# Moving the last head pair's normalisation and half an output projection across the query-block boundary of a fused attention and channel-mix layer

## The chip, the cores and the metric

The kernel runs on one Trainium2 chip, on all 8 cores, each core taking one batch element of shape 4096 x 1024. The cores do not exchange data. The metric is the device time in microseconds (us) of the slowest core.

## The reference

Each core computes, for its own x of 4096 tokens and 1024 channels:

```
h   = LN(LN(x))                      # the first LN plain, the second with gamma and beta
q, k, v = h Wq, h Wk, h Wv           # 16 heads of 64
a   = softmax(q k^T / 8) v           # over all 4096 keys, no mask
x1  = x + LN(a Wo)
xn  = LN(x1)
xr, xk = mixes of xn with xn one token earlier (mu_r, mu_k)
out = x1 + LN( sigmoid(xr W_r^T) * (relu(xk W_k^T)^2 W_v^T) )
```

## The kernel before

The program is raw: each engine has a queue written out by hand. `ph.op` appends an instruction to an engine's queue and `ph.wait` appends a wait on a semaphore; a queue is worked off in the order in which it was written. The work lies in stages: the first layer norms (to about 470 us), the q, k and v projections, attention (about 667 to 3097 us), what is left of the output projection, and the channel mix.

**Attention.** The outer loop `qc` (line 740) runs over 8 blocks of 512 queries. Inside, `pj` (line 752) runs over 8 head pairs, and inside that `kt` (line 758) over 32 tiles of 128 keys. For each `kt`, TensorE makes the scores of both heads (two matmuls, line 776) into one of two halves of `ps_sc`, ScalarE takes their exponential in one instruction of 128x1024 (line 854), and TensorE multiplies an earlier tile's exponentials, that of `kt - 2`, by v (line 842, accumulating in `ps_o`). The scores of tile `kt` wait for the exponential of tile `kt - 2`, since they share a half. So ScalarE has at most two tiles of scores ahead of it.

**The end of a head pair.** The last two products with v (line 869, `tail_mm2`) are held back and put behind the scores of `kt = 0` of the next pair. VectorE then copies `ps_o` to `stage` (line 881). Row 64 holds the softmax sum; its reciprocal is taken on VectorE (line 899, two instructions), or, for the last pair of a block, on ScalarE as a Ln and an Exp (lines 888 and 893). TensorE spreads the reciprocal over 64 partitions (line 910, called `pending` in the code, "the broadcast" here), VectorE multiplies (line 921) and SyncE's queue stores the result to DRAM (line 928). Inside a block the broadcast is put in TensorE's queue at `kt == 8` of the next pair (line 786). For the last pair of a block it is put directly behind that pair's tail (line 939).

**The output projection and layer norm** (the `p3a` steps) of a block run inside the next block, in four tiles of 128 tokens, each made of pieces put in at `kt == 8` of a pair:

- `T_ec(ti, ec)`: 8 matmuls for one half of the columns into `ps_w3` (line 619) and a VectorE copy to `wo3_sb` (line 627). There is one `ps_w3`, so TensorE waits for the previous copy before it begins the next half.
- `Av`: VectorE statistics of `wo3_sb` (line 639). `As`: a small Ln and Exp on ScalarE (lines 650, 653).
- `Bv`: VectorE normalises, adds x and takes statistics again (lines 666, 670, 676, 680). It reads `wo3_sb`. `Bs`: a second small Ln and Exp (lines 687, 690).
- `C`: VectorE writes the normalised tile (line 704), GpSimd's queue stores x1 and xn.
- `stepT` is the load of x (SyncE's queue, line 603), both `T_ec`, and `Av`. `p3a_loads` loads the block's attention result (8 transfers, line 596).

Tiles 0 to 2 of a block have their `stepT` at pairs 1, 3 and 5. Tile 3 (`t3b`, called `e3` in the next block) straddles the block boundary: `T_ec(t3b, 0)` stands ahead of the last tail, then come the tail and the broadcast, then `T_ec(t3b, 1)` and `Av`. Only after these come the scores of the next block. `As` and `Bv` of that tile stand at pair 0, `Bs` and `C` at pair 1.

Of the kernel before, what the change touches and what calls it, by code (L numbers as in the profile page):

```python
# [53 lines left out]
def build_nc(S=4096, D=1024, H=16, dh=64):  # L54
    CT = D // 128
    NT = S // 128
    QC = S // 512
    KT = S // 128
    NP = H // 2
    EC = D // 512  # L60
# [19 lines left out]
    with ExitStack() as top:  # L80
# [483 lines left out]
        pending = [None]  # L564
# [65 lines left out]
        def p3a_T(ti):  # L630
            for ec in range(EC):
                p3a_T_ec(ti, ec)
# [13 lines left out]
        def p3a_As(ti):  # L646
            ppw = ti % 2
            ph.wait("scalar", s_v, a3c[ti])
            ph.op("scalar", lambda e, ppw=ppw:
                  e.activation(rs3_sb[ppw][:, 0:1], mv3_sb[ppw][:, 1:2], AF.Ln, bias=ceps_sb[:]))  # L650
            ph.drain("scalar")
            ph.op("scalar", lambda e, ppw=ppw:
                  e.activation(rs3_sb[ppw][:, 0:1], rs3_sb[ppw][:, 0:1], AF.Exp, scale=-0.5),
                  inc=s_s)
            r3c[ti] = s_s.n
# [65 lines left out]
        def p3a_stepT(ti):  # L721
            p3a_x3load(ti)
            p3a_T(ti)
            p3a_Av(ti)
# [15 lines left out]
        for qc in range(QC):  # L740
# [11 lines left out]
            for pj in range(NP):  # L752
# [5 lines left out]
                for kt in range(KT):  # L758
# [26 lines left out]
                    if kt == min(8, KT - 1):  # L785
                        if pending[0] is not None:
                            pending[0]()
                            pending[0] = None
                        if pj == NPH and qc + 1 < QC:
                            ph.wait("sync", s_sct, sct_half_mark)  # L790
                            qtc_load(qc + 1, 0)
                        if qc >= 1:
                            t0 = 4 * (qc - 1)
                            e3 = t0 - 1
                            if NP >= 8:
                                if pj == 0:
                                    if qc >= 2:
                                        p3a_As(e3)
                                        p3a_Bv(e3)
                                    p3a_loads(qc - 1)  # L800
                                elif pj == 1:
                                    if qc >= 2:
                                        p3a_Bs(e3)
                                        p3a_C(e3)
                                    p3a_stepT(t0)
                                elif pj in (2, 4, 6):
                                    k = pj // 2 - 1
                                    p3a_As(t0 + k)
                                    p3a_Bv(t0 + k)
                                elif pj in (3, 5, 7):  # L810
                                    k = (pj - 3) // 2
                                    p3a_Bs(t0 + k)
                                    p3a_C(t0 + k)
                                    if k < 2:
                                        p3a_stepT(t0 + k + 1)
                            else:
                                if pj == 0:
                                    if qc >= 2:
                                        p3a_As(e3)
                                        p3a_Bv(e3)  # L820
                                    p3a_loads(qc - 1)
                                    if qc >= 2:
                                        p3a_Bs(e3)
                                        p3a_C(e3)
                                    p3a_stepT(t0)
                                else:
                                    p3a_As(t0 + pj - 1)
                                    p3a_Bv(t0 + pj - 1)
                                    p3a_Bs(t0 + pj - 1)
                                    p3a_C(t0 + pj - 1)  # L830
                                    if pj < NP - 1:
                                        p3a_stepT(t0 + pj)
# [98 lines left out]
                attn_iter += 1  # L931
            if qc >= 1:
                t3b = 4 * (qc - 1) + 3
                p3a_x3load(t3b)
                p3a_T_ec(t3b, 0)
            if tail_mm2[0] is not None:
                tail_mm2[0]()
                tail_mm2[0] = None
            if pending[0] is not None:
                pending[0]()  # L940
                pending[0] = None
            if qc >= 1:
                for _ec in range(1, EC):
                    p3a_T_ec(t3b, _ec)
                p3a_Av(t3b)
            attn_spill_after_qc[qc] = (d_attn[0].n, d_attn[1].n)
            sct_before_qc[qc + 1] = s_sct.n
        if tail_mm2[0] is not None:
# [4 lines left out]
            pending[0] = None  # L953
        NTI = 4 * QC
        if QC >= 2:
            p3a_As(4 * (QC - 2) + 3)
            p3a_Bv(4 * (QC - 2) + 3)
        p3a_loads(QC - 1)
        if QC >= 2:
            p3a_Bs(4 * (QC - 2) + 3)  # L960
            p3a_C(4 * (QC - 2) + 3)
        for ti in range(4 * (QC - 1), NTI):
            p3a_stepT(ti)
            p3a_As(ti)
# [337 lines left out]
```

How the kernel before makes its waits and increments, by code:

```python
    def op(self, eng, fn, inc=None, k=1):  # L31
        if inc is not None:
            self.q[eng].append(lambda e, fn=fn, s=inc.h, k=k: fn(e).then_inc(s, k))
            inc.n += k
        else:
            self.q[eng].append(fn)
# [1 line left out]
    def wait(self, eng, sem, val=None):  # L38
        v = sem.n if val is None else val
        if v > 0:
            self.q[eng].append(lambda e, s=sem.h, v=v: e.wait_ge(s, v))
```

## Time and profile before

| what | value |
|---|---|
| time, median of 2 runs | 3797.49 us (3790.28 to 3804.7) |
| the profiled execution | 3795.25 us |
| its span on the slowest core (core 6) | 3793.3 us |
| spans of the 8 cores | 3769.1 to 3793.3 us |
| busy, share of the span | TensorE 77%, ScalarE 65%, VectorE 35%, GpSimd 3% |

The shares are averages over stages with different limits. The span runs from the core's first to its last instruction. In the rows below, a view of the timeline gives the start and the length in us, then engine, line, operation, output <- input with shapes, the count, and in brackets how long the engine had sat idle before it and which instruction released it. PE is TensorE, DVE is VectorE, ACT is ScalarE. "x2" means two instructions in one row. The chain of waits gives the start in us, the length in us and the work.

### The profile page before, as it was taken

What the parts mean: (1) busy time and instruction counts of PE and PEld (TensorE: products, weight loads), DVE (VectorE), ACT (ScalarE), POOL (GpSimd) and SP (SyncE); (2) the same over time, 40 slices, a digit from 0 to 9 for tenths busy, and PEclk for the clock granted to TensorE, in tenths of its full rate; (3) what the DMA queues carried; (4) which work ended last, traced back from release to release, by engine and by line L of the source; (5) the groups of instructions that cost most, each with busy time, mean ns of one, the idle gap of its engine ahead of it and who ended that gap; (6) DMA issues with size and microseconds to landing.
All of it is one profiled execution on the core that took longest, in us unless ns stands there. A gap on an engine that the chain in (4) does not pass through costs nothing.

```text
span 3793.3 us, 38064 instructions; the slowest of 8 cores (3769.1 to 3793.3 us)
## 1 busy us (share of the span) xinstructions
PE 2930.7 (77%) x12228; PEld 929.5 (25%) x12322; DVE 1319.0 (35%) x1826; ACT 2477.9 (65%) x2803; POOL 107.7 (3%) x201
## 2 busy tenths in 40 slices
PE   0178877988888888888888888888888871675675
PEld 0033333222222222222222222222222220232232
DVE  3533333222223242323233233324322422545444
ACT  3421121899888789888888898878979850333333
POOL 1000000000000000000000000000000001000000
PEclk9599999999999999999999999999999985888897
DMA  8612110100100100100101010010010017043341
GB/s 199 161 28 43 24 45 23 26 9 5 33 23 21 39 24 23 34 27 24 40 17 32 17 41 23 21 39 30 17 40 21 24 56 130 20 103 56 73 94 67
DMA packets 138460, 168.20 MB, mean 44 GB/s; under 512 B 77840, under 2 KB 102416, under 8 KB 138272
## 3 DMA queue, kind: packets, MB, share of 16 engines
q1 hardware_dynamic: 110976, 92.31, 10.4%
q0 software_dynamic: 22688, 65.07, 6.6%
q10 hardware_dynamic: 4608, 8.39, 0.6%
q8 instruction: 108, 1.77, 0.2%
q14 instruction: 80, 0.66, 0.1%
HBM read 96.49 MB, written 67.14 MB: 43 GB/s over the span
## 4 chain that ended last, share of the span: by engine, by line
PE 58%; DVE 20%; issue 7%; ACT 5%; SPq 4%; DMA 3%; DVEq 2%; ACTq 1%; POOL 0%; POOLq 0%
PE ps_o L842 23%; PE ps_sc L776 16%; DVE stage L899 10%; PE ps_sc L412 6%; SPq L1046 4%; PE ps_sc L456 3%; PE ps_w L619 3%; PE ps_bcj L910 2%; DVEq L44 2%; PE ps_o L869 2%; ACT exp_sb L854 1%; DVE sq_sb L366 1%; DVE xrT_sb L1077 1%; DVE stage L881 1%; DMA wk_sb<-wk 1%
## 5 line engine op out<-in xcount | busy, mean ns | idle before, releaser
L854 ACT ACTIVATE exp_sb<-ps_sc,bias_cols 128x1024 bf16<-128x1024 f32 x2048 | 2082.9, 1163 | 291.5 <-PE ps_sc L776 272.5
L842 PE MATMUL ps_o<-exp_sb,v_sb 128*65 128x512 bf16 x3840 | 1224.4, 401 | 17.9 <-DVE stage L881 17.9
L776 PE MATMUL ps_sc<-qtc_sb,kT_sb 64*128 64x512 bf16 x4096 | 821.8, 391 | 141.0 <-ACT exp_sb L854 40.0
L881 DVE COPY stage<-ps_o 65x512 f32<-65x512 f32 x128 | 82.2, 682 | 1436.2 <-PE ps_o L869 1436.2
L776 PEld LDWEIGHTS ps_sc<-qtc_sb,kT_sb 64*128 64x128 bf16 x4096 | 243.2, 93 | 1069.8 <-issue 1069.8
L842 PEld LDWEIGHTS ps_o<-exp_sb,v_sb 128*65 128x65 bf16 x3840 | 274.8, 111 | 493.1 <-issue 488.5
L899 DVE RECIPROCAL stage<-stage 1x512 f32<-1x512 f32 x112 | 367.1, 3315 | 5.5 <-issue 0.4
L1105 PE MATMUL ps_wo<-wrt_sb,xrT_sb 128*128 128x512 bf16 x501 | 132.6, 421 | 145.8 <-DVE xkT_sb L1086 83.5
L424 ACT ACTIVATE qstage<-ps_sc,bqk_sb 128x512 bf16<-128x512 f32 x64 | 44.0, 687 | 263.2 <-PE ps_sc L412 263.2
L1167 PE MATMUL ps_wo<-wvt_sb,kact_sb 128*128 128x512 bf16 x502 | 126.8, 413 | 97.7 <-DVE gg_sb L1197 84.5
L619 PE MATMUL ps_w<-wo_sb,at_sb 128*128 128x512 bf16 x483 | 134.2, 426 | 81.4 <-DVE wo_sb L627 69.8
L910 PE MATMUL ps_bcj<-stage,ones128f 1*64 1x512 f32 x256 | 74.9, 655 | 91.3 <-DVE stage L899 58.6
L1187 ACT ACTIVATE g_sb<-rt_sb,ch_sb 128x1024 bf16<-128x1024 bf16 x32 | 36.4, 1138 | 160.8 <-DVE gg_sb L1197 160.8
L438 ACT ACTIVATE kT_sb<-ps_sc,bqk_sb 128x512 bf16<-128x512 f32 x64 | 44.0, 687 | 136.0 <-PE ps_sc L412 136.0
L921 DVE TENSOR_TENSOR attnb<-stage,ps_bcj 64x512 bf16<-64x512 f32 x128 | 87.7, 685 | 124.2 <-PE ps_bcj L910 122.1
L412 PE MATMUL ps_sc<-xat_sb,wq_sb 128*128 128x512 bf16 x500 | 121.0, 400 | 1.4 <-issue 1.0
L412 PE MATMUL ps_sc<-xat_sb,wk_sb 128*128 128x512 bf16 x501 | 120.5, 399 | 1.1 <-issue 0.7
L456 PE MATMUL ps_sc<-wv_sb,xat_sb 128*128 128x512 bf16 x501 | 112.8, 383 | 0.7 <-issue 0.2
L1133 PE MATMUL ps_k<-xkT_sb,wkt_sb 128*128 128x512 bf16 x502 | 111.3, 379 | 0.5
L1105 PEld LDWEIGHTS ps_wo<-wrt_sb,xrT_sb 128*128 128x128 bf16 x512 | 53.0, 106 | 224.7 <-issue 180.0
L374 PE MATMUL ps_w<-sq_sb,ones128b 128*1 128x512 bf16 x32 | 12.2, 383 | 114.2 <-DVE sq_sb L366 114.2
L1167 PEld LDWEIGHTS ps_wo<-wvt_sb,kact_sb 128*128 128x128 bf16 x512 | 52.5, 105 | 172.0 <-issue 123.6
(118 smaller groups left out, 1645.2 us busy)
## 6 DMA issues: line engine op xcount, KB each, us to landing
x_sb<-x SPq DMA_DIRECT2D x64, 512.0 KB, 5.2
x_h<-x1r_sb POOLq DMA_DIRECT2D x32, 512.0 KB, 2.9
x1c_sb<-x_h POOLq DMA_DIRECT2D x8, 2048.0 KB, 20.8
out<-ob_sb SPq DMA_DIRECT2D x8, 2048.0 KB, 12.0
xa_h<-xa_sb ACTq DMA_DIRECT2D x32, 256.0 KB, 5.0
qt_h<-qstage POOLq DMA_DIRECT2D x64, 128.0 KB, 2.2
qtc_sb<-qt_h SPq DMA_DIRECT2D x16, 512.0 KB, 5.1
attn_h<-attnb SPq DMA_DIRECT2D x128, 64.0 KB, 2.2
```

What stands on the lines that cost most here:

```text
L412: e.matmul(ps_sc[:, b * 512:(b + 1) * 512], w[:, c * D + o * 128: c * D + o * 128 + 128], xat_sb[:, (pxt * CT + c) * 512:(pxt * CT + c + 1 ...
L456: e.matmul(ps_sc[:, b * 512:(b + 1) * 512], xat_sb[:, (pxt * CT + c) * 512 + it * 128: (pxt * CT + c) * 512 + it * 128 + 128], wv_sb[:, c ...
L619: e.matmul(ps_w3[:], at3_sb[:, c * 512 + it * 128: c * 512 + it * 128 + 128], wo_sb[:, c * D + ec * 512: c * D + ec * 512 + 512], start=st ...
L776: e.matmul(ps_sc[:, (bp + r2) * 512:(bp + r2 + 1) * 512], kT_sb[lo:lo + 64, pj * S + kt * 128: pj * S + (kt + 1) * 128], qtc_sb[lo:lo + 64 ...
L842: e.matmul(ps_o[r2][0:65, :], v_sb[:, ktg * HW + hh * 65: ktg * HW + hh * 65 + 65], exp_sb[:, eo + r2 * 512: eo + r2 * 512 + 512], start=s ...
L854: e.activation(exp_sb[:, eo:eo + 1024], ps_sc[:, bp * 512:(bp + 2) * 512], AF.Exp, bias=bias_cols[:, pj:pj + 1], scale=0.125),
L881: e.tensor_copy(stage_sb[si][0:65, :], ps_o[r2][0:65, :]), inc=s_aev)
L899: e.reciprocal(stage_sb[si][64:65, :], stage_sb[si][64:65, :]),
L910: e.matmul(ps_bc[r2], ones128f[64:65, :], stage_sb[si][64:65, :], start=True, stop=True, tile_position=(64, 64 * r2)), inc=s_bct)
L1046: e.dma_start_transpose(out=o, in_=a), inc=d_tr3[pp], k=16)
L1105: e.matmul(ps_wo[ppw][:, ec * 512:(ec + 1) * 512], xrT_sb[:, (pp * CT + c) * 512 + it * 128: (pp * CT + c) * 512 + it * 128 + 128], wrt_sb ...
L1167: e.matmul(ps_wo[ppw][:, ec * 512:(ec + 1) * 512], kact_sb[:, c * 512 + it * 128: c * 512 + it * 128 + 128], wvt_sb[:, c * D + ec * 512: c ...
```

## The change

For the kernel's shape (8 pairs in a block) the change does five things:

1. The broadcast of a block's last pair is no longer put at the block's end. It stays pending and goes to `kt == 8` of pair 0 of the next block, as for the other pairs. After the last block it is put in directly, as before.
2. `T_ec(t3b, 1)` and `Av(t3b)` move from the block's end to `kt == 8` of pair 0, behind that broadcast.
3. `As` and `Bv` of that tile move from pair 0 to pair 1, ahead of `stepT(t0)`. `Bs` and `C` of it move from pair 1 to pair 2.
4. The other tiles' pieces shift: `As` and `Bv` from pairs 2, 4, 6 to 3, 5, 7; `Bs` and `C` from 3, 5, 7 to 4, 6 and the block's end; `stepT` of the second and third tile from pairs 3 and 5 to 4 and 6.
5. The code behind the last block takes the same pieces in the new order.

```diff
                                 if pj == 0:
                                     if qc >= 2:
-                                        p3a_As(e3)
-                                        p3a_Bv(e3)
+                                        for _ec in range(1, EC):
+                                            p3a_T_ec(e3, _ec)
+                                        p3a_Av(e3)
                                     p3a_loads(qc - 1)
                                 elif pj == 1:
                                     if qc >= 2:
+                                        p3a_As(e3)
+                                        p3a_Bv(e3)
+                                    p3a_stepT(t0)
+                                elif pj == 2:
+                                    if qc >= 2:
                                         p3a_Bs(e3)
                                         p3a_C(e3)
-                                    p3a_stepT(t0)
-                                elif pj in (2, 4, 6):
-                                    k = pj // 2 - 1
+                                elif pj in (3, 5, 7):
+                                    k = (pj - 3) // 2
                                     p3a_As(t0 + k)
                                     p3a_Bv(t0 + k)
-                                elif pj in (3, 5, 7):
-                                    k = (pj - 3) // 2
+                                elif pj in (4, 6):
+                                    k = pj // 2 - 2
                                     p3a_Bs(t0 + k)
                                     p3a_C(t0 + k)
-                                    if k < 2:
-                                        p3a_stepT(t0 + k + 1)
+                                    p3a_stepT(t0 + k + 1)
...
             if qc >= 1:
                 t3b = 4 * (qc - 1) + 3
+                if NP >= 8:
+                    p3a_Bs(t3b - 1)
+                    p3a_C(t3b - 1)
                 p3a_x3load(t3b)
                 p3a_T_ec(t3b, 0)
             if tail_mm2[0] is not None:
                 tail_mm2[0]()
                 tail_mm2[0] = None
-            if pending[0] is not None:
-                pending[0]()
-                pending[0] = None
-            if qc >= 1:
-                for _ec in range(1, EC):
-                    p3a_T_ec(t3b, _ec)
-                p3a_Av(t3b)
...
         if QC >= 2:
-            p3a_As(4 * (QC - 2) + 3)
-            p3a_Bv(4 * (QC - 2) + 3)
+            t3p = 4 * (QC - 2) + 3
+            for _ec in range(1, EC):
+                p3a_T_ec(t3p, _ec)
+            p3a_Av(t3p)
         p3a_loads(QC - 1)
         if QC >= 2:
-            p3a_Bs(4 * (QC - 2) + 3)
-            p3a_C(4 * (QC - 2) + 3)
+            p3a_As(t3p)
+            p3a_Bv(t3p)
+            p3a_Bs(t3p)
+            p3a_C(t3p)
```

## Rows read from the trace of the kernel before

**Rows 1.** The page's costliest group: busy us, mean ns, idle before it, releaser.

```profile
L854 ACT ACTIVATE exp_sb<-ps_sc,bias_cols 128x1024 bf16<-128x1024 f32 x2048 | 2082.9, 1163 | 291.5 <-PE ps_sc L776 272.5
```

**Rows 2.** The chain of waits: the tails of pairs 7, 0, 1 and 2, then 7, 0.

```profile
1551.73 0.88 PE ps_o L869 x4
...
1598.80 1.11 PE ps_o L869 x4
...
1638.03 1.11 PE ps_o L869 x4
...
1673.54 1.11 PE ps_o L869 x4
...
2168.28 0.88 PE ps_o L869 x4
...
2213.42 1.11 PE ps_o L869 x4
```

**Rows 3.** The timeline at the boundary between the fourth and the fifth block.

```profile
1545.66 5.26 ACT L854 ACTIVATE exp_sb<-ps_sc,bias_cols 128x1024 bf16<-128x1024 f32 x5
...
1551.57 1.03 PE L869 MATMUL ps_o<-exp_sb,v_sb 128*65 128x512 bf16 x4
1552.70 1.28 DVE L881 COPY stage<-ps_o 65x512 f32<-65x512 f32 x2 [23.65 <-PE ps_o L869]
1554.08 1.14 ACT L888 ACTIVATE stage<-stage 1x512 f32<-1x512 f32 x2 [3.15 <-DVE stage L881]
1555.29 1.14 ACT L893 ACTIVATE stage<-stage 1x512 f32<-1x512 f32 x2
...
1556.69 1.97 PE L910 MATMUL ps_bcj<-stage,ones128f 1*64 1x512 f32 x4 [4.09 <-ACT stage L893]
...
1560.27 0.69 DVE L627 COPY wo_sb<-ps_w 128x512 f32<-128x512 f32 x1
...
1561.11 3.57 PE L619 MATMUL ps_w<-wo_sb,at_sb 128*128 128x512 bf16 x8 [2.46 <-DVE wo_sb L627]
...
1565.43 3.12 ACT L854 ACTIVATE exp_sb<-ps_sc,bias_cols 128x1024 bf16<-128x1024 f32 x3 [8.99 <-PE ps_sc L776]
...
1568.94 1.11 ACT L854 ACTIVATE exp_sb<-ps_sc,bias_cols 128x1024 bf16<-128x1024 f32 x1 [0.39 <-PE ps_sc L776]
...
1570.47 4.13 ACT L854 ACTIVATE exp_sb<-ps_sc,bias_cols 128x1024 bf16<-128x1024 f32 x4 [0.42 <-PE ps_sc L776]
```

**Rows 4.** Busy time by stretch there; the third number from the end is TensorE's granted clock.

```profile
1558.00:1559.00 1.00, 0.65 (x2) 0.00 (x0) 0.16 (x1) 0.00 (x0) 0.00 (x0) 0.50 0.00 0
...
1570.00:1571.00 1.00, 1.00 (x6) 0.24 (x4) 0.00 (x0) 0.58 (x2) 0.00 (x0) 0.88 0.90 264
```

**Rows 5.** The timeline around kt = 8 of pair 1 of the fifth block.

```profile
1607.44 0.33 ACT L687 ACTIVATE rs<-mv,ceps_sb 128x1 f32<-128x1 f32 x1
...
1608.18 1.08 PE L910 MATMUL ps_bcj<-stage,ones128f 1*64 1x512 f32 x4 [1.06 <-DVE stage L899]
...
1609.44 1.40 DVE L921 TENSOR_TENSOR attnb<-stage,ps_bcj 64x512 bf16<-64x512 f32 x2 [1.51 <-PE ps_bcj L910]
1610.77 0.80 DVE L704 TENSOR_SCALAR xn_sb<-x1r_sb,mv,rs 128x1024 bf16<-128x1024 f32 x1
...
1611.60 0.69 DVE L627 COPY wo_sb<-ps_w 128x512 f32<-128x512 f32 x1
...
1612.44 1.89 PE L619 MATMUL ps_w<-wo_sb,at_sb 128*128 128x512 bf16 x8 [1.34 <-DVE wo_sb L627]
...
1615.18 9.15 ACT L854 ACTIVATE exp_sb<-ps_sc,bias_cols 128x1024 bf16<-128x1024 f32 x9 [6.13 <-PE ps_sc L776]
```

**Rows 6.** The timeline at pair 2: the first and last instruction of Bv.

```profile
1650.00 0.80 DVE L666 TENSOR_SCALAR x1r_sb<-wo_sb,mv,rs 128x1024 f32<-128x1024 f32 x1
...
1653.72 0.21 DVE L680 BATCH_NORM_AGGREGATE mv<-st 128x2 f32<-128x12 f32 x1
```

**Rows 7.** The timeline at the first boundary, where no projection runs yet.

```profile
951.53 3.12 ACT L854 ACTIVATE exp_sb<-ps_sc,bias_cols 128x1024 bf16<-128x1024 f32 x3 [2.89 <-PE ps_sc L776]
```

More of the change, by code:

```diff
@@ L818, in build_nc @@
                                     if qc >= 2:
+                                        for _ec in range(1, EC):
+                                            p3a_T_ec(e3, _ec)
+                                        p3a_Av(e3)
                                         p3a_As(e3)
@@ L955, in build_nc @@
         if QC >= 2:
-            p3a_As(4 * (QC - 2) + 3)
-            p3a_Bv(4 * (QC - 2) + 3)
+            t3p = 4 * (QC - 2) + 3
+            for _ec in range(1, EC):
+                p3a_T_ec(t3p, _ec)
+            p3a_Av(t3p)
         p3a_loads(QC - 1)
         if QC >= 2:
-            p3a_Bs(4 * (QC - 2) + 3)
-            p3a_C(4 * (QC - 2) + 3)
+            p3a_As(t3p)
+            p3a_Bv(t3p)
+            p3a_Bs(t3p)
+            p3a_C(t3p)
         for ti in range(4 * (QC - 1), NTI):
```

## The prediction

> **What bounds the kernel now.** I read the page first, then the chain of waits through the attention stage, then the timeline at one block boundary and around kt = 8 of the pairs behind it, and last the granted clock there. On the page, ScalarE's exponential is the largest single item and sits idle 291.5 us before its instructions, 272.5 of it for scores [rows 1]. So in attention ScalarE sets the pace while it is fed (9 exponentials in 9.15 us, so 1.01 us per key tile [rows 5]), and time is lost where TensorE delivers scores late. A change here is worth what it does to those gaps. The chain of waits gives the length of a pair from tail to tail [rows 2]: pair 0 takes 1598.80 - 1551.73 = 47.07 us, pair 1 39.23, pair 2 35.51. Thirty-two tiles at 1.01 are 32.2. Pair 0 is the dear one. Of the six boundaries that have a projection tile across them, four show 47.1 and two show 45.14, as the second set of rows 2 does. The mean is 46.4.
>
> **The boundary, step by step** [rows 3]. The last exponential ends at 1550.92. Tail to 1552.60, two copies to 1553.98, Ln and Exp on ScalarE to 1556.43, broadcast to 1558.66, multiplies and the copy of the projection half to 1560.96, eight matmuls to 1564.68, first scores, and the next exponential at 1565.43. ScalarE is idle 3.15 and then 8.99 us. TensorE had been idle 4.09 us before the broadcast, and from there it is granted 0.50 (1.2 GHz) until it returns in the slice at 1570 [rows 4]. This is why the same eight matmuls take 3.57 us here and 1.89 in pair 1 [rows 3, 5], and why two later exponentials wait another 0.39 and 0.42 us [rows 3].
>
> **What the change removes at the boundary.** The first two score tiles of the next block now follow the tail at once, so they are done by about 1553.6, while ScalarE still works on the reciprocal. The exponential then waits for ScalarE alone: Ln and Exp end at 1556.43, and the moved `Bs`, a small Ln and Exp, adds about 0.6 us, the gap between the start of the small Ln and the next exponential in pair 1 (1607.44, with the 0.33 us Ln in rows 5, and an Exp of like size behind it). So it starts at about 1557.1 instead of 1565.43: 8.3 us earlier. What stays: the wait for copies and the Ln and Exp are on the path as before. TensorE still pauses from 1553.6 to the end of the first exponential at 1558.2, 4.6 us, as long as the 4.09 us pause after which it was at 1.2 GHz. I therefore charge slow tiles after it: at 1.2 GHz the rows show 0.4 us lost per tile; 0.6 to 1.9 us in all, I take 1.2 against the 0.8 of before.
>
> **What it adds at kt = 8 of pair 0.** VectorE's queue now holds, in this order: the wait for the broadcast, the two multiplies, `C(t3b-1)`, the copy of `T_ec(t3b,0)`. The copy was ready to go at the boundary but stands behind a broadcast that TensorE sends only at kt = 8. `T_ec(t3b,1)` waits for that copy, and behind it on TensorE wait the product with v of tile 6 and the scores of tile 9, so ScalarE. That is the pattern of pair 1 [rows 5]: broadcast, multiplies 1.40, C 0.80, copy 0.69, eight matmuls 1.89, and 6.13 us of ScalarE idle plus 0.6 of the small Ln and Exp, 6.7 in all (39.23 - 32.5 gives the same). In pair 0 the broadcast needn't wait 1.06 us for the reciprocal, since it was made on ScalarE long before: 6.75 - 1.05 = 5.7 us. The first half's matmuls, missing here, were hidden under the multiplies there and save nothing. What pair 0 had before at kt = 8, `As` and `Bv`, cost 0.6 and leaves.
>
> The Trainium skill (TensorE: Matmul & The Clock Gate, section "Architectural detail") says that VectorE and ScalarE are strict first-in first-out. The copy at 1560.27, of matmuls that ended before 1551.8, agrees [rows 3]. Were it not so, pair 0 would pay only the broadcast and the eight matmuls, which is the third rival below.
>
> **What it adds at pair 1.** In front of the copy of `T_ec(t0,0)` VectorE now runs `Bv`, from 1650.00 to 1653.93 or 3.9 us [rows 6], in place of `C`, 0.80. `T_ec(t0,1)` starts 3.1 us later, and so do the scores and ScalarE. TensorE's pause in front of it grows from 1.34 [rows 5] to 4.4 us.
>
> **The clock at these two pauses.** At pair 0 TensorE pauses for 0.18 + 1.40 + 0.80 + 0.69 and the hand-overs, 3.2 us, behind a short broadcast; at pair 1 for 4.4. No row of before has a pause of 3.2 with high clock after it; 1.34 kept it [rows 5], 2.46 at 1.2 GHz did not raise it [rows 3]. Bounds: nothing, if the clock stays at 2.4 GHz; at the other end the eight matmuls take 3.57 - 1.89 = 1.7 us more and four tiles after them lose 0.4 each, 3.3 in all. I take 1.5 for each pause, nearer to the 4.09 us row than to the 1.34 one but for half of the stretch only.
>
> **The sum for one boundary.** Pair 0 before: 13.7 from tail to first exponential (1565.43 - 1551.73) and 33.37 behind it, which holds 0.8 of slow tiles and 0.6 of `As`, leaving 31.97. Pair 0 after: 5.35 + 31.97 + 1.2 + 5.7 + 1.5 = 45.7, against the mean of 46.4: 0.7 us gained. Pair 1: 3.1 + 1.5 = 4.6 lost. Net 3.9 us lost. With the clock's terms at their lower ends (0.6, 0, 0) it is 43.6 and 3.1, so 0.3 lost; at their upper ends (1.9, 3.3, 3.3) 48.2 and 6.4, so 8.2 lost.
>
> **The rest.** Six boundaries of this kind: 23 us lost. At the first boundary there is no projection: the 2.89 us idle of ScalarE before the first exponential goes [rows 7], and the broadcast, free of its wait, costs about 0.9 at kt = 8: 2 gained. After the last block `C` stands in front of the copy: 0.8 lost. The other pairs trade places: three pairs keep a `stepT` with `C` before it, at 39.2, and the others hold `As`/`Bv` or `Bs`/`C` at 35.5. SyncE's queue is held up behind the last pair's stores until kt = 8 of pair 0, about 13 us. Behind them stand the load of x for tile 3, the second half of q and `p3a_loads`; they are needed at pair 1 (some 35 us later), pair 4 and pair 1. `p3a_loads` now waits for `T_ec(e3,1)`, about 12 us later than before, and must land within a pair: hidden. GpSimd's stores move by a pair and nothing reads them in attention. Sum: 23 - 2 + 1 = 22 us lost. From the profiled execution, 3795.25 + 22 = 3817; the median of the runs shown is 2.2 us above that execution, so I give 3819.
>
> **The rivals.**
> 1. The clock never falls at the two new pauses, and falls shortly at the boundary. Per boundary 0.3 us lost, in all 6 x 0.3 - 2 + 1 = 1 us: 3798, no change. For it: pair 1 kept its clock through its present pause. Against it: the pauses are two to three times as long.
> 2. The clock falls at all three and stays down long. 6 x 8.2 - 1 = 48 us lost: 3846. For it: at the boundary the low stretch lasts from 1557 to 1570. Against it: there TensorE paused again in the middle.
> 3. The other side: VectorE's queue doesn't hold the copy back to kt = 8, because the copy gets past the multiplies. Pair 0 then pays 1.1 for the broadcast and 1.9 for the matmuls instead of 5.7 + 1.5, that is 4.2 less, and pair 1, by the same freedom, 3.1 + 1.5 less. 3.9 - 8.8 = -4.9 per boundary, 30 us gained: 3767. It decides from a held-up time under 3.9 us less than counted. Against it: the copy at 1560.27 [rows 3].
> 4. The change doesn't do what it says: the first exponential still comes late, for instance since scores of tile 0 wait for something else. The boundary gain of 8.3 goes while both costs stay: 6 x 12.2 = 73 us lost, 3870. Only q's first half could hold them, and it is loaded at pair 4 of the block before.
>
> **How the numbers follow.** Forecast 0.60, rival 1 0.20, rival 2 0.10, rival 3 0.07, rival 4 0.03. The range takes in the forecast and rivals 1 and 2, with some us below rival 1 for the scatter of the runs (3790 to 3805) : 3790 to 3848. About 2% is what a measurement of this kernel can tell from no change, 76 us; only more than any case here gets there: faster by over 2% 0.01, within 2% 0.96, slower by over 2% 0.03.
>
> **What would show it.** After the change the first exponential of a block should follow the ScalarE Exp of the reciprocal by under 1 us, with no 8.99 us gap. At kt = 8 of pair 0 ScalarE should be idle 5 to 8 us for scores, released by line 776, with the broadcast's own wait near nothing. In pair 1 the gap should be about 9 to 11 us instead of 6.13. Pair 0 should take 43.6 to 48.2 us, pair 1 42.3 to 45.6, the others 35.5 or 39.2. If pair 0 is under 42 us, the queue argument is wrong; if pair 1 stays at 39, `Bv` is hidden and I have missed what hides it; if both match and the clock stays at 1.00, rival 1 holds.

## The result and the profile after

The changed kernel takes 3816.11 us (median of 15 runs) against 3791.96 us for the kernel before (14 runs on the same chips). The ratio is 1.006, with an interval of 1.0044 to 1.0076: about 23 us slower, and under 2%. The forecast was 22 us lost and a time of 3819 us. The profiled executions lie closer together, 3812.71 us against 3795.25, which is 17.5 us. In some executions of every kernel here the cores of one die, or of both, show a lower granted clock and take some per cent longer; the ratios and the pair times below leave these out.

From here on, lines behind the changed code are numbered seven higher: the exponential is L861, the late products with v L876, the broadcast L917, its multiplies L928. The costliest group again, with the idle time before it, to be held against [rows 1]:

```profile
L861 ACT ACTIVATE exp_sb<-ps_sc,bias_cols 128x1024 bf16<-128x1024 f32 x2048 | 2085.4, 1164 | 323.4 <-PE ps_sc L776 304.6 <-PE ps_o L876 17.8 <-issue 0.4
```

ScalarE's work is the same and its wait for scores grew from 272.5 to 304.6 us. Each of the two profiles is of the slowest core of its execution; the mean over all cores, below, is a fairer measure than this difference of 32 us.

The tails of pairs 7, 0, 1 and 2 in the chain of waits (start and length in us), which answer to [rows 2]:

```profile
1250.19 0.88 PE ps_o L876 x4
...
1296.34 1.11 PE ps_o L876 x4
...
1340.60 1.11 PE ps_o L876 x4
...
1376.17 1.11 PE ps_o L876 x4
```

Pair 0 takes 46.15 us, pair 1 44.26 and pair 2 35.57. Pair 0 is 0.9 us shorter than in [rows 2], and pair 1 is 5 us longer. The same subtraction for all tails on all eight cores gives this table; the numbers are means over the six blocks with a tile carried over from the block before (the third to the eighth), in us, and the last column is the mean from the first tail to the last.

| kernel | pair 0 | 1 | 2 | 3 | 4 | 5 | 6 | 7 | block | first to last tail |
|---|---|---|---|---|---|---|---|---|---|---|
| before | 46.54 | 39.45 | 35.63 | 39.61 | 35.48 | 39.41 | 35.45 | 36.34 | 307.9 | 2395.0 |
| changed | 46.06 | 44.16 | 35.69 | 34.80 | 39.22 | 35.50 | 39.62 | 36.60 | 311.7 | 2414.9 |

The changed kernel loses 3.7 us per block: 0.5 gained at pair 0, 4.7 lost at pair 1, and 0.5 gained in the other six. Over the attention stage it loses 19.9 us.

**The boundary** in the timeline, which answers to [rows 3]:

```profile
1874.41 1.14 ACT L895 ACTIVATE stage<-stage 1x512 f32<-1x512 f32 x2 [3.15 <-DVE stage L888]
1875.62 1.14 ACT L900 ACTIVATE stage<-stage 1x512 f32<-1x512 f32 x2
1876.79 0.29 ACT L687 ACTIVATE rs<-mv,ceps_sb 128x1 f32<-128x1 f32 x1
1877.15 0.20 ACT L690 ACTIVATE rs<-rs 128x1 f32<-128x1 f32 x1
1877.35 3.12 ACT L861 ACTIVATE exp_sb<-ps_sc,bias_cols 128x1024 bf16<-128x1024 f32 x3
1878.61 0.61 PE L776 MATMUL ps_sc<-qtc_sb,kT_sb 64*128 64x512 bf16 x2 [5.14 <-ACT exp_sb L861]
...
1880.85 1.11 ACT L861 ACTIVATE exp_sb<-ps_sc,bias_cols 128x1024 bf16<-128x1024 f32 x1 [0.38 <-PE ps_sc L776]
...
1882.39 1.11 ACT L861 ACTIVATE exp_sb<-ps_sc,bias_cols 128x1024 bf16<-128x1024 f32 x1 [0.42 <-PE ps_sc L776]
...
1883.74 4.13 ACT L861 ACTIVATE exp_sb<-ps_sc,bias_cols 128x1024 bf16<-128x1024 f32 x4 [0.24 <-PE ps_sc L776]
```

The first exponential follows ScalarE's four small instructions at once. The gap of 8.99 us for scores [rows 3] is gone. In its place TensorE pauses 5.14 us, and the three waits behind it (0.38, 0.42, 0.24) are the slow tiles.

**kt = 8 of pair 0**, a few microseconds later:

```profile
1886.33 1.07 PE L917 MATMUL ps_bcj<-stage,ones128f 1*64 1x512 f32 x4
1887.61 1.40 DVE L928 TENSOR_TENSOR attnb<-stage,ps_bcj 64x512 bf16<-64x512 f32 x2 [13.30 <-PE ps_bcj L917]
1888.93 0.80 DVE L704 TENSOR_SCALAR xn_sb<-x1r_sb,mv,rs 128x1024 bf16<-128x1024 f32 x1
...
1889.77 0.69 DVE L627 COPY wo_sb<-ps_w 128x512 f32<-128x512 f32 x1
...
1890.61 3.33 PE L619 MATMUL ps_w<-wo_sb,at_sb 128*128 128x512 bf16 x8 [3.21 <-DVE wo_sb L627]
...
1894.80 23.22 ACT L861 ACTIVATE exp_sb<-ps_sc,bias_cols 128x1024 bf16<-128x1024 f32 x23 [6.93 <-PE ps_sc L776]
```

VectorE had been idle 13.30 us in front of its multiplies, with the copy of a half that was finished at the boundary behind them. TensorE then waits 3.21 us for that copy, and ScalarE 6.93 us for scores. This is the gap of pair 1 [rows 5] over again, at a second place.

**kt = 8 of pair 1**, now with Bv in front of the copy:

```profile
1305.73 1.28 PE L917 MATMUL ps_bcj<-stage,ones128f 1*64 1x512 f32 x4 [1.05 <-DVE stage L906]
1306.94 3.34 PE L619 MATMUL ps_w<-wo_sb,at_sb 128*128 128x512 bf16 x8
1307.18 1.40 DVE L928 TENSOR_TENSOR attnb<-stage,ps_bcj 64x512 bf16<-64x512 f32 x2 [1.71 <-PE ps_bcj L917]
1308.50 0.80 DVE L666 TENSOR_SCALAR x1r_sb<-wo_sb,mv,rs 128x1024 f32<-128x1024 f32 x1
...
1312.23 0.21 DVE L680 BATCH_NORM_AGGREGATE mv<-st 128x2 f32<-128x12 f32 x1
1312.47 0.69 DVE L627 COPY wo_sb<-ps_w 128x512 f32<-128x512 f32 x1
1313.31 3.55 PE L619 MATMUL ps_w<-wo_sb,at_sb 128*128 128x512 bf16 x8 [3.03 <-DVE wo_sb L627]
...
1317.72 8.15 ACT L861 ACTIVATE exp_sb<-ps_sc,bias_cols 128x1024 bf16<-128x1024 f32 x8 [11.12 <-PE ps_sc L776]
```

ScalarE's gap is 11.12 us, against 6.13 in [rows 5]. Both halves run slow here, 3.34 and 3.55 us instead of the 1.89 us that eight such matmuls take at 1.00. The granted clock at the boundary and at pair 0 (third number from the end, as in [rows 4]) falls and comes back twice:

```profile
1880.00:1881.00 1.00, 1.00 (x4) 0.29 (x4) 0.00 (x0) 0.62 (x2) 0.00 (x0) 0.50 0.00 0
...
1886.00:1887.00 1.00, 0.99 (x6) 0.29 (x6) 0.00 (x0) 1.00 (x2) 0.00 (x0) 1.00 0.00 0
...
1892.00:1893.00 1.00, 1.00 (x4) 0.29 (x2) 0.00 (x0) 0.00 (x0) 0.00 (x0) 0.50 0.37 45
...
1894.00:1895.00 1.00, 1.00 (x6) 0.24 (x4) 0.86 (x2) 0.20 (x1) 0.00 (x0) 1.00 0.96 385
```

### The profile page after: what moved, and what is told of

Its sections match the earlier page's. It is cut to its first block, busy times and chain, and to the rows that moved or that the text cites. A ratio compares the mean times of both kernels' runs of the same rounds, so it can differ in the third digit from the quotient of the medians.

```text
span 3811.2 us, 38158 instructions; the slowest of 8 cores (3791.5 to 3811.2 us)
## 1 busy us (share of the span) xinstructions
PE 2977.0 (78%) x12322; PEld 937.7 (25%) x12322; DVE 1318.5 (35%) x1826; ACT 2481.7 (65%) x2803; POOL 108.0 (3%) x201
## 4 chain that ended last, share of the span: by engine, by line
PE 59%; DVE 21%; issue 6%; ACT 4%; SPq 3%; DMA 3%; DVEq 2%; ACTq 1%; POOL 0%; POOLq 0%
PE ps_o L849 23%; PE ps_sc L776 16%; DVE stage L906 10%; PE ps_sc L412 6%; PE ps_w L619 3%; SPq L1053 3%; PE ps_sc L456 3%; DVEq L44 2%; PE ps_bcj L917 2%; PE ps_o L876 2%; DVE sq_sb L366 1%; DMA wk_sb<-wk 1%; DVE xrT_sb L1084 1%; DVE stage L888 1%; DVE xkT_sb L1090 1%
## 5 line engine op out<-in xcount | busy, mean ns | idle before, releaser
L861 ACT ACTIVATE exp_sb<-ps_sc,bias_cols 128x1024 bf16<-128x1024 f32 x2048 | 2085.4, 1164 | 323.4 <-PE ps_sc L776 304.6
L849 PE MATMUL ps_o<-exp_sb,v_sb 128*65 128x512 bf16 x3840 | 1229.9, 403 | 17.9 <-DVE stage L888 17.9
L619 PE MATMUL ps_w<-wo_sb,at_sb 128*128 128x512 bf16 x512 | 173.4, 500 | 87.8 <-DVE wo_sb L627 80.1
L928 DVE TENSOR_TENSOR attnb<-stage,ps_bcj 64x512 bf16<-64x512 f32 x128 | 87.6, 685 | 188.9 <-PE ps_bcj L917 186.9
L1194 ACT ACTIVATE g_sb<-rt_sb,ch_sb 128x1024 bf16<-128x1024 bf16 x32 | 36.4, 1138 | 140.7 <-DVE gg_sb L1204 140.7
L917 PE MATMUL ps_bcj<-stage,ones128f 1*64 1x512 f32 x256 | 72.7, 636 | 61.8 <-DVE stage L906 57.7
L619 PEld LDWEIGHTS ps_w<-wo_sb,at_sb 128*128 128x128 bf16 x512 | 56.4, 118 | 211.6 <-issue 187.9
```

The costliest lines, as they stand in the source:

```text
L619: e.matmul(ps_w3[:], at3_sb[:, c * 512 + it * 128: c * 512 + it * 128 + 128], wo_sb[:, c * D + ec * 512: c * D + ec * 512 + 512], start=st ...
L849: e.matmul(ps_o[r2][0:65, :], v_sb[:, ktg * HW + hh * 65: ktg * HW + hh * 65 + 65], exp_sb[:, eo + r2 * 512: eo + r2 * 512 + 512], start=s ...
L861: e.activation(exp_sb[:, eo:eo + 1024], ps_sc[:, bp * 512:(bp + 2) * 512], AF.Exp, bias=bias_cols[:, pj:pj + 1], scale=0.125),
L917: e.matmul(ps_bc[r2], ones128f[64:65, :], stage_sb[si][64:65, :], start=True, stop=True, tile_position=(64, 64 * r2)), inc=s_bct)
```

## The experiments

The theory: VectorE works its queue in order, as the place of the copy in the rows above shows. Whatever stands in it between a broadcast and the copy of a projection half is time in which TensorE, and behind it ScalarE, wait. The main rivals: the wait at the boundary is what counts and the rest is hidden; or the loss comes from the clock and not from the order of the queues.

All pair times below are means over eight cores and six blocks, 48 places in all, of one profiled execution, worked out as in the table above. Ratios are to the kernel before, run on the same chip beside each experiment, each with its 95% interval. Two of them differ for certain only where their intervals don't touch. Where it is said how long TensorE was at 0.50 in a pair, that is worked out from the mean granted clock between two tails.

### One part undone: the broadcast back at the block's end

```diff
                 tail_mm2[0] = None
+            if pending[0] is not None:
+                pending[0]()
+                pending[0] = None
             attn_spill_after_qc[qc] = (d_attn[0].n, d_attn[1].n)
```

> The changed kernel with one part undone: the broadcast of a block's last pair stands again at the block's end, behind its tail; T_ec(t3b,1) and Av stay at kt = 8 of pair 0. Theory of the held-up copy (the forecast): the VectorE copy of T_ec(t3b,0) is done at the boundary again, so at kt = 8 of pair 0 TensorE is held only for the eight matmuls. The boundary gives back the broadcast at 1.2 GHz and what hangs on it, 2.4 us (first exponential 7.7 us after the tail instead of 5.4), but the stall at kt = 8 falls from about 6.9 to about 1.1 us. Pair 0 about 41.8 us against 46.0 in the changed kernel; six such boundaries give 25 us, so a ratio to the kernel before of about 0.999. Rival (the wait at the boundary is what costs, and what is put off to kt = 8 is nearly hidden): undoing it costs 2.4 us or more per boundary, pair 0 about 48.4, ratio about 1.010.

A second expectation stands for another run of the same kernel, from which the numbers below are:

> The same kernel as in the first run of this edit (broadcast back at the block's end, T_ec(t3b,1) left at kt = 8 of pair 0), for an undisturbed profile. In the first one, on a core that was little disturbed, pair 0 took 41.7 to 43.7 us. Theory of the held-up copy: on all undisturbed cores pair 0 is 41.5 to 43 us, against 46.0 in the changed kernel, and the ratio is 1.006 less 3 to 4 us for each of six boundaries, 1.000 to 1.001. Rival: the gain at pair 0 comes back as longer pairs 1, 4 and 6, where the granted clock falls more often; then the ratio stays at 1.004 or more although pair 0 is short.

Measured: ratio 1.0012 (0.9972 to 1.0052). Pair 0 42.37 us (42.79 in the profile of the first run). The timeline of the boundary and kt = 8:

```profile
1561.51 3.12 ACT L861 ACTIVATE exp_sb<-ps_sc,bias_cols 128x1024 bf16<-128x1024 f32 x3 [1.99 <-PE ps_sc L776]
...
1570.15 1.90 PE L619 MATMUL ps_w<-wo_sb,at_sb 128*128 128x512 bf16 x8
...
1572.90 23.22 ACT L861 ACTIVATE exp_sb<-ps_sc,bias_cols 128x1024 bf16<-128x1024 f32 x23 [1.22 <-PE ps_sc L776]
```

With the broadcast early, the copy is made early too. The eight matmuls of pair 0 start without a wait, run in 1.90 us and cost ScalarE 1.22 us instead of 6.93; the boundary pays 1.99 us for it. Pair 0 is 3.7 us shorter than in the changed kernel, so within pair 0 putting the broadcast off costs more than it brings. But only part arrives: pairs 2, 3 and 6 are 0.5, 0.9 and 0.7 us longer than in the changed kernel (36.21, 35.72, 40.29), and the stage from first to last tail is 7 us shorter (2408.0) where 22 stood to be won. The whole time doesn't settle it either, since the interval of this ratio touches that of the changed kernel (1.0044 to 1.0076). The rival of the second expectation holds in part, though in other pairs than it named. TensorE was at 0.50 in pairs 2, 3 and 6 for 5.3, 3.6 and 2.8 us, against 3.8, 0.8 and 1.0 in the changed kernel, so the time came back with the clock. Why the clock falls in these pairs more often is not shown.

### Bv away from the copy at pair 1

```diff
                                 elif pj == 1:
-                                    if qc >= 2:
-                                        p3a_As(e3)
-                                        p3a_Bv(e3)
                                     p3a_stepT(t0)
...
+                    if kt == 20 and qc >= 2 and pj == 0 and NP >= 8:
+                        p3a_As(4 * (qc - 1) - 1)
+                        p3a_Bv(4 * (qc - 1) - 1)
                     if kt >= 2:
                         ktg = kt - 2
```

> The changed kernel with As and Bv of tile 3 put at kt = 20 of pair 0 instead of in front of stepT at kt = 8 of pair 1. Theory of the forecast: Bv stands in front of the copy of T_ec(t0,0) in VectorE's queue and holds TensorE and ScalarE; without it, and without C in that place, pair 1 falls from 44.25 to about 38.8 us (what pair 1 of the second block has, where no tile is carried over), and pair 0 grows by the 0.6 us of the small Ln and Exp. Per boundary 4.9 us gained, 29 us in all, ratio to the kernel before about 0.998. Rival (pair 1 is long for another reason, the low clock after the broadcast or the transfer of at3): pair 1 stays above 42 us and the ratio above 1.003.

Measured: ratio 0.9998 (0.9979 to 1.0018), 17.6 us less in attention than the changed kernel. Pair 0 46.61. Pair 1 40.81, the mean of three kinds: 38.85 us at 21 of the 48 places, where the clock stays at 1.00; 40.50 at 9; 43.27 at 18. A place of the first kind, then one of the last:

```profile
2850.80 1.90 PE L619 MATMUL ps_w<-wo_sb,at_sb 128*128 128x512 bf16 x8
...
2853.65 1.89 PE L619 MATMUL ps_w<-wo_sb,at_sb 128*128 128x512 bf16 x8 [0.94 <-DVE wo_sb L627]
...
2856.39 1.11 ACT L861 ACTIVATE exp_sb<-ps_sc,bias_cols 128x1024 bf16<-128x1024 f32 x1 [5.98 <-PE ps_sc L776]
```

```profile
1301.54 3.59 PE L619 MATMUL ps_w<-wo_sb,at_sb 128*128 128x512 bf16 x8
...
1306.08 3.57 PE L619 MATMUL ps_w<-wo_sb,at_sb 128*128 128x512 bf16 x8 [0.94 <-DVE wo_sb L627]
...
1311.13 5.14 ACT L861 ACTIVATE exp_sb<-ps_sc,bias_cols 128x1024 bf16<-128x1024 f32 x5 [10.60 <-PE ps_sc L776]
```

The wait for the copy is down from 3.03 to 0.94 us in both, as expected, and 38.85 us is the expected length. What remains in the last kind is clock: both halves take 3.6 us, 1.7 more each than at 2.4 GHz, and ScalarE waits 10.60 us without any Bv in the way. The rival (over 42 us by the low clock) holds at these 18 places, which are only 0.9 us shorter than the changed kernel's 44.16. In the changed kernel the clock is low somewhere in pair 1 at all 48 places. So Bv holds up the copy as the theory has it, but most of what its removal brought came with the clock, which then stayed up at 21 places.

### The held-up copy let go

```diff
+                    if kt == 20 and qc >= 1 and pj == 7 and NP >= 8:
+                        t3b = 4 * (qc - 1) + 3
+                        p3a_Bs(t3b - 1)
+                        p3a_C(t3b - 1)
+                        p3a_x3load(t3b)
+                        p3a_T_ec(t3b, 0)
                     if kt >= 2:
...
                 t3b = 4 * (qc - 1) + 3
-                if NP >= 8:
-                    p3a_Bs(t3b - 1)
-                    p3a_C(t3b - 1)
-                p3a_x3load(t3b)
-                p3a_T_ec(t3b, 0)
...
```

> The changed kernel with Bs and C of tile 2 and the first half T_ec(t3b,0) of tile 3 put at kt = 20 of pair 7, ahead of the end of the block, so that its VectorE copy no longer stands behind the wait for the put-off broadcast. Nothing else is changed. Theory of the held-up copy: T_ec(t3b,1) at kt = 8 of pair 0 follows the broadcast at once, ScalarE's gap there falls from 6.9 to about 2.2 us; the tail at the boundary starts about 0.8 us sooner; the first half costs about 1.1 us at kt = 20. Pair 0 about 41.3 us, per boundary some 4.4 us gained, 26 us in all, ratio about 0.999. Rival (the stall at kt = 8 is the work of TensorE itself and the clock, not the queue order): pair 0 stays at 45 us or more and the ratio at 1.004 or more.

Here too a second expectation stands for another run, from which the numbers below are:

> The same kernel as in the first run of this edit (Bs and C of tile 2 and T_ec(t3b,0) at kt = 20 of pair 7), for an undisturbed profile. Theory of the held-up copy: pair 0 about 41.2 us as on the cores of the first run that were little disturbed, pair 1 about 44.8, ratio 0.999 to 1.000. Rival: pair 0 at 45 or more, ratio 1.004 or more.

Measured: ratio 0.9966 (0.9915 to 1.0018). Pair 0 41.20 (41.30 in the profile of the first run), 4.9 us shorter than in the changed kernel:

```profile
1569.04 1.07 PE L923 MATMUL ps_bcj<-stage,ones128f 1*64 1x512 f32 x4
1570.05 1.90 PE L619 MATMUL ps_w<-wo_sb,at_sb 128*128 128x512 bf16 x8
...
1572.80 23.21 ACT L867 ACTIVATE exp_sb<-ps_sc,bias_cols 128x1024 bf16<-128x1024 f32 x23 [2.22 <-PE ps_sc L776]
```

The matmuls follow the broadcast at once and ScalarE waits 2.22 us, as expected. TensorE does the same work at this place as in the changed kernel, so the 4.7 us between 6.93 and 2.22 were the queue and the slow matmuls behind the pause. Of 4.9 us per block, 2.1 come back in the other pairs, most of it at pair 3 (36.28 against 34.80), where TensorE was at 0.50 for 4.6 us instead of 0.8. The stage is 17.9 us shorter.

### Both edits

> The changed kernel with both edits: As and Bv of tile 3 at kt = 20 of pair 0, and Bs, C of tile 2 with T_ec(t3b,0) at kt = 20 of pair 7. If the two stalls are separate, as the forecast has it, the gains add: 4.9 + 4.4 = 9.3 us per boundary, 56 us in all against the changed kernel, ratio to the kernel before about 0.991. Rival (one stall merely moves to the next place, since TensorE has no slack left in a pair): the gains don't add, ratio 0.996 or more.

Measured: ratio 0.9903 (0.9872 to 0.9935). Pair 0 41.76, pair 1 41.52, the stage 47.0 us shorter than in the changed kernel against 17.6 and 17.9 for the two alone. The gains add, and 11.5 us more: each edit alone had part of its gain come back in other pairs, and together they keep it. The extra was not expected and goes with the clock (pair 3 is 34.60 here and 36.28 with the copy let go alone). The place is right too: this kernel keeps all that the change does at the boundary and is 27 us faster than the kernel before in attention.

### The suspected work made fivefold

```diff
+            for _x in range(4 if (ti % 4 == 2 and ti < 4 * (QC - 1)) else 0):
+                ph.op("vector", lambda e, off=off, xno=xno, ppw=ppw:
+                      e.tensor_scalar(xn_sb[:, xno:xno + D], x1r_sb[:, off:off + D],
+                                      mv3_sb[ppw][:, 2:3], rs3_sb[ppw][:, 1:2],
+                                      ALU.subtract, ALU.mult))
+                ph.drain("vector")
```

> The changed kernel with the VectorE instruction of C (0.80 us) done five times instead of once for tile 2 of each block, that is at the end of the block, in front of the copy of T_ec(t3b,0); the four extra ones write the same values. Theory of the held-up copy: VectorE's work in that place is on the path one for one, so ScalarE's gap at kt = 8 of pair 0 grows by 4 x 0.8 = 3.2 us plus drains of about 0.3, pair 0 goes to about 49.5 us, seven such places give 24 us, ratio to the kernel before about 1.012. Rival (VectorE's work there is hidden, TensorE and the clock set the gap): no growth, ratio 1.006.

Measured: ratio 1.0137 (1.0109 to 1.0165). Pair 0 49.67, 3.61 us longer, and 22.1 us in the stage:

```profile
1258.85 3.48 DVE L705 TENSOR_SCALAR xn_sb<-x1r_sb,mv,rs 128x1024 bf16<-128x1024 f32 x4
...
1264.09 3.53 PE L619 MATMUL ps_w<-wo_sb,at_sb 128*128 128x512 bf16 x8 [6.77 <-DVE wo_sb L627]
...
1268.47 23.21 ACT L867 ACTIVATE exp_sb<-ps_sc,bias_cols 128x1024 bf16<-128x1024 f32 x23 [10.69 <-PE ps_sc L782]
```

3.48 us more of VectorE work in that place made TensorE's wait 3.56 us longer (3.21 to 6.77) and ScalarE's 3.76 (6.93 to 10.69). It is on the path one for one.

### The change with one number moved, and the kernel before with the same

In both kernels the broadcast and the pieces were put at kt = 10 instead of kt = 8:

```diff
-                    if kt == min(8, KT - 1):
+                    if kt == min(10, KT - 1):
```

> The kernel before with one number changed: the broadcast, and with it the pieces of the projection, at kt = 10 instead of kt = 8. No part of the change under study is in it. In the kernel before TensorE waits 1.06 us for the reciprocal in front of the broadcast of 56 pairs, and behind it the granted clock falls in most pairs without a stepT. Theory: both the wait and the fall go. Pairs without a stepT fall from 35.4 to about 33.9 us, pairs with one from 39.2 to 38.1, pair 0 stays at 46 to 47: about 10 us per block, 75 us in all, ratio about 0.980. Rival (the large gain of the spread kernel with kt = 10 over the one with kt = 8 needs the spread, because a stepT behind the broadcast makes the clock fall anyway): only the 1.06 us of pairs without a stepT, ratio 0.99 or more.

Measured, for the kernel before: ratio 0.9646 (0.9564 to 0.9728), the stage 2286.9 us instead of 2395.0. This is a larger gain than either expectation. Pairs without a stepT take 33.16, pair 1 38.18, pair 0 45.93. First the broadcast of pair 2 in the kernel before, with the exponential and the clock behind it, then the same place at kt = 10:

```profile
1647.42 1.07 PE L910 MATMUL ps_bcj<-stage,ones128f 1*64 1x512 f32 x4 [1.06 <-DVE stage L899]
...
1649.85 1.11 ACT L854 ACTIVATE exp_sb<-ps_sc,bias_cols 128x1024 bf16<-128x1024 f32 x1 [1.57 <-PE ps_sc L776]
...
1650.00:1651.00 1.00, 1.00 (x4) 0.10 (x2) 0.93 (x3) 0.96 (x1) 0.00 (x0) 0.50 0.00 0
```

```profile
1611.85 1.07 PE L910 MATMUL ps_bcj<-stage,ones128f 1*64 1x512 f32 x4
...
1612.74 22.35 ACT L854 ACTIVATE exp_sb<-ps_sc,bias_cols 128x1024 bf16<-128x1024 f32 x22
...
1612.00:1620.00 8.00, 7.76 (x34) 1.95 (x32) 4.92 (x7) 7.88 (x11) 0.53 (x1) 1.00 0.23 82
```

The broadcast no longer waits, no gap is left in front of the exponentials, and the clock stays at 1.00. A pause of 1.06 us in front of the 1.07 us broadcast, with the low clock behind it, had cost 2.3 us in a pair (35.5 to 33.16).

> The changed kernel with one number changed: the broadcast and the pieces at kt = 10 instead of kt = 8. Its partner is the kernel before with the same number changed, ratio 0.965 and 3686 us in its profile, whose pairs without a stepT take 33.15 us, those with one 38.15 and pair 0 45.4 to 48.4. There the granted clock no longer falls in ordinary pairs, so what is left of the difference is what the change does itself. Theory of the forecast: pair 1 is 3.1 us longer for Bv and up to 1.5 more for the clock after its pause, 41.3 to 43; pair 0 45 to 46 against a mean of 46.3; 3 to 4 us lost at each of six boundaries, 18 to 25 us, ratio about 0.971. Rival (the loss of the changed kernel comes from the clock falling in more of its pairs, not from the order of the queues): with the clock's falls gone the two are equal within 5 us, ratio 0.965.

Measured, for the changed kernel at kt = 10: ratio 0.9771 (0.9743 to 0.98). Between the two:

| kernel, kt = 10 | pair 0 | 1 | 2 | 3 | 4 | 5 | 6 | 7 | block | first to last tail |
|---|---|---|---|---|---|---|---|---|---|---|
| before | 45.93 | 38.18 | 33.16 | 38.25 | 33.16 | 38.17 | 33.18 | 34.26 | 294.3 | 2286.9 |
| changed | 46.32 | 43.64 | 33.17 | 33.28 | 38.14 | 33.18 | 38.14 | 34.30 | 300.2 | 2319.7 |

Six of the eight pairs agree to 0.1 us when those with a stepT are matched. All the difference is at the two places that the change touches, 0.4 lost at pair 0 and 5.5 at pair 1, 32.8 us in the stage. The rival, that the changed kernel loses by the clock's falls in ordinary pairs, is out: with those gone it loses more, not less. Expected were 18 to 25 us; pair 1 was 5.5 us longer instead of 3.1 to 4.6. Its timeline in the changed kernel:

```profile
1573.61 1.90 PE L619 MATMUL ps_w<-wo_sb,at_sb 128*128 128x512 bf16 x8
...
1580.02 3.57 PE L619 MATMUL ps_w<-wo_sb,at_sb 128*128 128x512 bf16 x8 [4.50 <-DVE wo_sb L627]
...
1585.08 1.11 ACT L861 ACTIVATE exp_sb<-ps_sc,bias_cols 128x1024 bf16<-128x1024 f32 x1 [10.48 <-PE ps_sc L776]
```

This is the pause that the prediction drew for pair 1: a first half at full clock, then 4.50 us (4.4 forecast). At all 48 places the eight matmuls behind it are slow, 3.2 to 3.6 us, so the clock's price stands near its upper bound and not at the 1.5 taken.

### Nothing behind a broadcast

All pieces but `p3a_loads` were taken out of kt = 8 and of the block's end and given key tiles of their own (below are the lines put in; those taken out are not shown). The broadcast is put off at the boundary as in the change.

```diff
+                    if NP >= 8 and qc >= 1:
+                        tb = 4 * (qc - 1)
+                        if kt == 12:
+                            if pj == 0 and qc >= 2:
+                                p3a_Bs(tb - 1)
+                                p3a_C(tb - 1)
+                            elif pj in (2, 4, 6):
+                                p3a_Bs(tb + pj // 2 - 1)
+                                p3a_C(tb + pj // 2 - 1)
+                            elif pj in (1, 3, 5, 7):
+                                p3a_x3load(tb + pj // 2)
+                                p3a_T_ec(tb + pj // 2, 0)
+                        elif kt == 19 and pj in (1, 3, 5, 7):
+                            p3a_T_ec(tb + pj // 2, 1)
+                            p3a_Av(tb + pj // 2)
+                        elif kt == 25 and pj in (1, 3, 5, 7):
+                            p3a_As(tb + pj // 2)
+                            p3a_Bv(tb + pj // 2)
```

> All pieces of the projection at key tiles of their own: the broadcast at kt = 8 of every pair and put off at the boundary as in the changed kernel; per tile T_ec(.,0) at kt = 12, T_ec(.,1) and Av at kt = 19, As and Bv at kt = 25 of pairs 1, 3, 5, 7; Bs and C at kt = 12 of the pair after. No copy stands behind a broadcast or Bv. By the theory of queue order a stepT costs its two runs of eight matmuls only, about 1.1 us of ScalarE each, instead of 6.7: pairs 1, 3, 5 about 37.4 against 39.2 in the kernel before, pair 7 about 38, pair 0 about 40 against 46.4. Per block some 5.5 + 6.4 - 2.6 = 9 to 10 us, 65 us over seven blocks, ratio about 0.983. Rival (the 16 matmuls must be paid in full wherever they are): pairs with a stepT stay at 39, ratio about 0.993.

Measured: ratio 0.9861 (0.9829 to 0.9893). Pair 0 39.94, pairs 1, 3 and 5 38.99, 38.39 and 38.57, pair 7 37.59. The pairs with a stepT came out 1 to 1.6 us above the expectation, with the clock still falling behind the broadcasts at kt = 8. With the broadcast at kt = 10 as well:

> The spread kernel with the broadcast at kt = 10 instead of kt = 8. In the kernel before TensorE waits 1.06 us in each pair for VectorE's reciprocal; two tiles later it is ready. If that wait is on the path, each of the 56 pairs with a VectorE reciprocal gains about 1 us, ratio 0.983 - 0.015 = 0.968. Rival (ScalarE has a tile in hand, so the broadcast itself hides in part and the wait too): half of it or less, ratio about 0.976.

Measured: ratio 0.9573 (0.9549 to 0.9596), a larger gain than either expectation, the stage 104 us shorter again (2235.8 against 2340.0). Pairs with a stepT 36.4 to 36.7, without 33.6. The last step fills TensorE's pause at the boundary:

> The spread kernel with kt = 10 and one more edit: the second half of tile 3, T_ec(t3b,1), stands behind the scores of kt = 1 of the next block's pair 0, where TensorE pauses 4.6 to 5.1 us for ScalarE's reciprocal and the first exponential; Av follows it, As and Bv at kt = 25 of pair 0, Bs and C at kt = 12 of pair 1. Its VectorE copy is held up until the broadcast, but nothing needs it before pair 1. Theory: eight matmuls go into idle time, pair 7 falls from 35.97 to about 34.9 us, and the shorter pause keeps the clock up or low for less long, so pair 0 falls from 40.0 to about 39: 2 us per block, 13 us in all, ratio 0.9573 - 0.0035 = 0.954. Rival (the matmuls stand in front of the scores of kt = 2 and delay them, or run at 1.2 GHz): no gain or a loss, ratio 0.957 or more.

Measured: ratio 0.9466 (0.9376 to 0.9555), the stage 2219.1 us, 16.8 less, pair 7 34.20 and pair 0 39.25. Its median is 3621.44 us, the fastest of all kernels here, 5% below the kernel before. The kernel without this step (3632.73) was not measured beside it, so the gain is read from the stage.

## Why the prediction was right, point by point

- **What bounds the kernel.** Right: over all the kernels here ScalarE's exponentials took 2077 to 2095 us, while its idle time before them ran from 126.5 us in the fastest to 334.8 in the one with the fivefold work.
- **The gain at the boundary, 8.3 us.** Right in kind and size. The exponential follows the small Exp at once. TensorE's pause was forecast as 4.6 us and is 5.14. The slow tiles were put at 1.2 us and measured 0.38 + 0.42 + 0.24 = 1.04.
- **The stall at kt = 8 of pair 0.** Right. TensorE's wait was worked out as 3.2 us and is 3.21; ScalarE's loss as 5.7 plus up to 3.3 for the clock, 1.5 taken, and its idle time is 6.93. But the sum counts the 0.6 us of the small Ln and Exp twice, in the 5.35 before the first exponential and again in the 5.7, where the changed kernel has no such instructions on ScalarE. Without it pair 0 comes to 45.1, and 46.06 was measured: 0.9 us were missed elsewhere. That the pair's gain agrees (0.7 forecast, 0.5 measured) is in part luck. The Trainium skill's rule on strict order in VectorE's queue (TensorE: Matmul & The Clock Gate, section "Architectural detail") is borne out: a copy ready since the boundary stood behind 13.30 us of waiting, and 3.48 us of extra work in front of it made TensorE wait 3.56 us longer.
- **Pair 1.** Right as a sum, 4.6 forecast and 4.7 measured over all cores, but its parts were placed wrongly. The broadcast and the first half were assumed to stay at 2.4 GHz. In the profile the clock falls before the first half (3.34 us), and the wait for the copy is then 3.03 us and not 4.4, because the first half itself takes part of that time. Nor do 3.1 for Bv and 1.5 for the clock simply add. Beside places with as long a time at 0.50 and no Bv, Bv costs 3.5 us where that time is about 3 us (44.03 against 40.50), 2.5 where it is about 7 (44.17 against 41.64, with both edits) and 1.0 where it is about 10 (44.24 against 43.27). That the sum came out to 0.1 us is luck.
- **Net per boundary.** 3.9 us lost forecast; 4.2 measured at the two pairs, and 3.7 per block, since the other six gained 0.5.
- **The rest.** Pair 0 of the second block went from 41.57 to 39.42 us: 2.1 gained, 2 forecast. The claim that other pairs only trade places is right to half a microsecond per block on the mean (with two pairs, 4 and 6, that keep a `stepT` behind `C`, and not three). That half comes mostly from pair 3, 34.80 instead of the 35.5 forecast, since the clock stayed at 1.00 there at 37 of 48 places. That was not forecast. Nothing in SyncE's held-up queue was late: in the profile neither the projection's matmuls nor the scores wait for a load.
- **The rivals.** The first (the clock never falls at the two new pauses) is refuted by the 0.50 rows; the third (the copy is not held back) by the copy's place and by the fivefold work; the fourth by the first exponential. The second (8.2 us at each boundary) was not reached: 3.7 us per block at kt = 8, and 5.9 at kt = 10, halfway between the forecast's 3.9 and it.

What the prediction didn't see is that the broadcast's wait of 1.06 us, used only as a term to take off, was, with the clock behind it, a larger cost than all that was being argued about: 108 us of the stage against 19.9. It stood in [rows 5].

## What to carry to other kernels

When work is put off in an in-order queue, look at what another engine has placed behind it: here one put-off broadcast held a finished copy, the copy held eight matmuls, and these held the scores. An insertion that two engines must pass back and forth (matmuls, copy, matmuls) should be split into pieces far enough apart that each is ready when its turn comes; doing so, and waiting two tiles longer before asking for the reciprocal, was worth 5% where the change alone cost 0.6%. Waiting the two tiles was worth 3.5% of it in the kernel before, by one number. Before rearranging the rare event, price the small wait that comes with every pair.

## What the runs showed of the hardware that was not expected

- A pause of TensorE of about 1.06 us, followed by the broadcast of 1.07 us (one row of fp32 weights), was followed by a granted clock of 0.50 (1.2 GHz) at all 144 places of pairs 2, 4 and 6 of the kernel before, for 3.4 us in the pair 2 shown above. The same broadcast without the pause, at kt = 10, kept the clock at 1.00 there at every place. Pairs without a stepT fell from 35.5 to 33.16 us. Longer pauses of 3.03, 3.21 and 5.14 us were followed by 0.50 too; one of 1.34 us in [rows 5], between two projection halves, was not.
- The pause alone doesn't decide it. In pairs 1, 3 and 5 of the kernel before, where the same pause and broadcast have eight matmuls right behind them, the clock fell behind the broadcast at 12 of 144 places only. Pair 3 of the changed kernel has no such matmuls and kept 1.00 at 37 of 48.
- Whether the clock falls at a given place differs from core to core and block to block in one execution: with Bv out of the way pair 1 took 38.85, 40.50 or 43.27 us. What decides between them stays open; no run here separates the length of the pause from what ran ahead of it or behind it.
